# Two fused decoder layers on one core: setup of the second layer placed earlier on TensorE, rank products placed behind back products, and GpSimd's offset addition bound to VectorE's x update

## What was changed

Six edits. POOL's offset addition for tiles 6 and up in layer 0 also waits for `x_done` of the tile that DVE updates in the same body. PE's turn of `xt` stands ahead of the wait for `normed` (layer 0) and for the context transfer (layer 1) and has a semaphore of its own, `xt_turned`, on which ACT's `tT` copy waits; the `kT` copy keeps the old one. `ranks` stands behind the `back` that it stood ahead of. Layer 1's `setup` stands ahead of layer 0's last `back`. Its wait for ACT's copies stands at layer 1's attention, and the wait for layer 0's last results only at the first product that needs them. ACT makes one exponential of one column behind its setup copies.

```diff
+        exp_first = f.take(1)
...
+            a.xt_turned = both_layers("a_xt_turned", l, NB)
...                                                      ACT, setup, layer 1
+                    nc.scalar.activation(exp_first[0:T], c0[0:T], ACT.Exp)
...                                                      ACT, attention
-                        act.wait_ge(a.turned.sem, a.turned.at(b + 1))
+                        act.wait_ge(a.xt_turned.sem, a.xt_turned.at(b + 1))
                         if due(b):
                             act.wait_ge(a.q_done.sem, a.q_done.at(b))
                         nc.scalar.copy(a.tT, ps[:, 2, 0:KD * T].rearrange("p (k t) -> p k t", k=KD)
...
+                        act.wait_ge(a.turned.sem, a.turned.at(b + 1))
                         if due(b - 1):
                             act.wait_ge(a.scores_done.sem, a.scores_done.at(b - 1))
                         nc.scalar.copy(a.kT[:, v % 2], ps[:, 0:KD, 0:S]).then_inc(a.kT_ready.sem, 1)
...                                                      PE, setup, layer 1
-                    pe.wait_ge(a.setup_act.sem, a.setup_act.at(3))
             def attention(l):
                 a = A[l.n]
+                if l.n == 1:
+                    pe.wait_ge(a.setup_act.sem, a.setup_act.at(3))
...                                                      PE, attention
                         pe.wait_ge(a.xt_ready.sem, a.xt_ready.at(b + 1))
+                        for k in range(KD):
+                            ins = nc.tensor.transpose(ps[:, 2, k * T:(k + 1) * T], a.xt[0:T, v % 2, k * P:(k + 1) * P],
+                                                      ident[0:T, 0:T])
+                        ins.then_inc(a.xt_turned.sem, 1)
                         if l.n == 0:
                             pe.wait_ge(a.normed.sem, a.normed.at(b + 1))
                         if l.n == 1:
                             landed = a.raw_in[b % KV1]
                             pe.wait_ge(landed.sem, landed.at(32 * (b // KV1 + 1)))
-                        for k in range(KD):
-                            nc.tensor.transpose(ps[:, 2, k * T:(k + 1) * T], a.xt[0:T, v % 2, k * P:(k + 1) * P],
-                                                ident[0:T, 0:T])
...
                             if due(b):
                                 pe.wait_ge(a.xpart_read.sem, a.xpart_read.at(b))
+                            else:
+                                pe.wait_ge(B[0].shared_read.sem, B[0].shared_read.at(NB))
...                                                      PE, shared
                         chunk(l, g, c)
-                        if (g, c) == (1, 0):
-                            ranks(l)
                         if (g, c) == (l.early - 1, l.FC - 1):
                             return
                         back(l, *last)
+                        if (g, c) == (1, 0):
+                            ranks(l)
...                                                      PE, shared_late
+                if l.n == 0:
+                    pe.wait_ge(m.mid_ready.sem, m.mid_ready.at(NB // GT * l.FC))
+                    setup(LAYERS[1])
                 back(l, g, l.FC - 1)
...                                                      PE, main
+            setup(LAYERS[0])
             for l in LAYERS:
-                setup(l)
-                if l.n:
-                    pe.wait_ge(B[0].shared_read.sem, B[0].shared_read.at(NB))
                 attention(l)
...                                                      POOL, attention
                         pool.wait_ge(a.xt_ready.sem, a.xt_ready.at(b + 1))
+                        if l.n == 0 and b >= 6:
+                            pool.wait_ge(a.x_done.sem, a.x_done.at(b - 5))
                         g_.tensor_tensor(tile_of(xs, b), tile_of(xs, b), offset[0:T], ALU.add
```

## The computation

```python
x = x + tanh(g_xattn[0]) * _L0_xattn_ref(_layernorm(x), ctx, mask, ...)
x = x + tanh(g_ffn[0])   * _L0_ffn_ref(_layernorm(x), ...)   # top 1 of 8 experts, F = 704, and a shared expert
x = x + tanh(g_xattn[1]) * _L1_xattn_ref(_layernorm(x), ctx, ...)
x = x + tanh(g_ffn[1])   * _L1_ffn_ref(_layernorm(x), ...)   # top 2 of 8 experts, F = 512, and a shared expert
```

## Where the time went without the edit

| | |
|---|---|
| median of 3 runs | 849.15 us (847.15 to 849.22) |
| profiled execution | 847.85 us, of which the span from first to last instruction is 846.1 us |
| busy of the span | PE 96%, PEld 68%, DVE 45%, ACT 34%, POOL 20% |
| PE instructions | 3840 |
| chain that ended last | PE 74%, DVE 5%, DMA 2%, ACT 1% |

### Profiler output for the unedited kernel

How to read it: one execution, slowest core, us unless ns; L and a number is a source line. 1 busy time by engine, 2 the same in 40 slices (tenths; PEclk the granted TensorE clock), 3 DMA queues, 4 the chain that set the end, 5 groups by cost and what they waited for, 6 DMA issues and landing times.

```text
span 846.1 us, 12672 instructions
## 1 busy us (share of the span) xinstructions
PE 815.4 (96%) x3840; PEld 576.5 (68%) x3840; DVE 377.3 (45%) x1417; ACT 290.7 (34%) x689; POOL 170.3 (20%) x201
## 2 busy tenths in 40 slices
PE   7999999999999999999989999999999999999996
PEld 6777786666676766766668888865656666666653
DVE  3789988472222222222356666559421112112117
ACT  2677775331122222222134555532122222222220
POOL 4111101222012222211101111022213333332310
PEclk9999999999999999999999999999999999999999
DMA  7467568202100101010275473500101111111118
GB/s 199 117 191 198 181 189 310 94 0 104 31 26 29 35 26 38 26 32 13 78 194 195 161 243 131 172 24 1 31 23 41 50 44 45 50 44 43 45 36 251
DMA packets 51515, 79.15 MB, mean 94 GB/s; under 512 B 8086, under 2 KB 34204, under 8 KB 51452
## 3 DMA queue, kind: packets, MB, share of 16 engines
q1 hardware_dynamic: 25936, 37.91, 15.0%
q10 hardware_dynamic: 19612, 24.92, 9.0%
q0 software_dynamic: 5904, 15.51, 6.2%
HBM read 65.44 MB, written 12.88 MB: 93 GB/s over the span
## 4 chain that ended last, share of the span: by engine, by line
PE 74%; DVE 5%; DMA 2%; issue 1%; ACT 1%; SPq 0%; DVEq 0%; POOLq 0%; ACTq 0%
PE ps L1243 26%; PE ps L1265 14%; PE ps L1127 7%; PE ps L1157 6%; PE ps L1276 4%; PE ps L967 2%; PE ps L1087 2%; PE ps L1019 2%; PE ps L1048 2%; PE ps L1054 2%; PE ps L1219 1%; PE ps L1010 1%; DMA work<-returned 1%; PE ps L997 1%; PE ps L1095 1%
## 5 line engine op out<-in xcount | busy, mean ns | idle before, releaser
L1243 PE MATMUL ps<-expert_weights,work 128*128 x280 | 126.1, 593 | 0.3 <-issue 0.3
L1243 PE MATMUL ps<-expert_weights,layer_constants 128*128 x336 | 103.1, 460 | 0.4 <-issue 0.4
L1243 PEld LDWEIGHTS ps<-expert_weights,work 128*128 128x128 f32 x280 | 50.5, 190 | 50.8 <-issue 50.8
L1243 PEld LDWEIGHTS ps<-expert_weights,layer_constants 128*128 128x128 f32 x336 | 62.2, 190 | 31.9 <-issue 0.7
L1773 DVE TENSOR_TENSOR work<-work,ps 128x512 f32<-128x512 f32 x35 | 24.1, 687 | 131.5 <-PE ps L1243 131.5
L1265 PEld LDWEIGHTS ps<-expert_weights,work 128*128 128x128 f32 x280 | 53.1, 190 | 22.7 <-issue 17.3
L1265 PE MATMUL ps<-expert_weights,work 128*128 x280 | 66.2, 379 | 0.8 <-ACT work L869 0.8
L1858 POOL TENSOR_TENSOR x_stream<-x_stream,layer_constants 112x256 f32<-112x256 f32 x32 | 25.0, 780 | 196.5 <-DVE expert_weights L1435 185.8
L1915 POOL DMA_INDIRECT returned<-work,ints x35 | 34.5, 987 | 137.0 <-PE ps L1219 117.0
L1265 PE MATMUL ps<-expert_weights,xn_turned 128*128 x252 | 61.9, 387 | 0.0
L869 ACT COPY work<-ps 128x512 f32<-128x512 f32 x35 | 20.5, 586 | 107.1 <-PE ps L1276 107.1
(11 more groups left out here) (320 smaller groups left out, 1436.0 us busy)
## 6 DMA issues: line engine op xcount, KB each, us to landing
expert_weights<-in_L_ffn_W_dram ACTq DMA_DIRECT2D x24, 512.0 KB, 5.0
work<-in_ctx_dram SPq DMA_DIRECT2D x32, 336.0 KB
expert_weights<-in_L_ffn_w_eDF_dram ACTq DMA_DIRECT2D x8, 704.0 KB, 5.3
expert_weights<-in_L_ffn_w_eDF_dram SPq DMA_DIRECT2D x8, 704.0 KB, 8.9
xn_rows<-expert_weights ACTq DMA_DIRECT2D x32, 112.0 KB, 2.9
work<-returned SPq DMA_DIRECT2D x16, 224.0 KB, 5.1
expert_weights<-mask_rows SPq DMA_DIRECT2D x16, 164.1 KB, 3.8
expert_weights<-in_L_ffn_w_eFD_dram ACTq DMA_DIRECT2D x4, 640.0 KB, 7.4
```

What stands on the lines that cost most here:

```text
L1243: ins = mm(ps[:, 2 * half + h, 0:l.FH], m.gT[:, u % 2, k], w.rearrange("p a f -> p (a f)"), start=(k == 0), stop=(k == KD - 1))
```

## On the chip

Change in run time: -0.82%.

The changed kernel takes 840.83 us in the median of six runs (839.84 to 844.86); the kernel before, beside it, 848.62. The ratio is 0.9918 (95% interval 0.9896 to 0.9940). The forecast was 841.8, in a range of 838.0 to 846.0. The profile shows this execution and not the median one; the stages show what it lost and gained. The lines of the changed kernel are 2 to 11 higher; the text gives both numbers.

The account below looks back on a forecast made before the run. PE, busy 96% of the span, was taken as the bound, with DVE's chain setting the pace in layer 0's attention. Terms 1.2 + 2.8 + 2.9 - 0.8 + 0.6 = 6.7 gave 841.8 us, range 838.0 to 846.0.

Parts of the forecast that it names:

- POOL's addition, 2.8: Layer 0's attention: the addition put behind line 1444 takes 0.35 off DVE's chain in 8 bodies, 2.8 us gained.
- rival A: Layer 0's attention: the moved addition lands on line 1479 and 2.1 us go back, giving 843.9; chance 0.13.
- The 4.4 of the rule of full blocking: Layer 0's attention: gain if POOL's addition blocked line 1444 fully, 0.55 a body, 4.4 in all; not used.
- `xt` in layer 0, 1.2: Layer 0's first bodies: early turns remove PE waits worth 1.9, partly at half speed; 1.2 us gained, bounds 0.4 to 2.5.
- if the clock rises at the same moment of time as before: Layer 0's first bodies: assumed unchanged clock rise, so work done sooner runs at half speed and is worth half.
- A later rise: Layer 0's first bodies: the clock rising later there was named as a sign that the prediction is wrong.
- rival D: Start of layer 0: the clock rises two bodies later, costing 10 us and giving 851.8; chance 0.05.
- Between the layers, 2.9: Start of layer 1: four PE waits, 3.8, go, less 0.9 for a late first copy; 2.9 us gained, bounds 1.5 to 3.8.
- Ranks, layer 0, cost 0.8: Layer 0's ranks: the chunk behind them waits 0.6 for DVE's copies, later results add some; cost 0.6 to 1.0, taken 0.8.
- Ranks, layer 1, gain 0.6: Layer 1's dispatch: back products fill PE's 2.0 wait, but DVE's chain sets the end; 0.6 us gained, bounds -1.6 to +1.6.
- rival B: Layer 1's dispatch gains nothing and falls to half clock elsewhere; 0.6 becomes -1.6, giving 844.0; chance 0.12.
- up to 0.4 for better or worse: Layer 1's dispatch: effect of additions of POOL and DVE meeting in other places, up to 0.4 us either way.

Follow-up runs that it names:

- second profile: The changed kernel run once more without any edit, beside other follow-up kernels; median 841.37 us, 0.9923 of the kernel before.
- no_ranks: The changed kernel with the rank products back ahead of the back products in both layers, other edits kept; 839.34 us, 0.9893 of the kernel before.
- pool_only: The kernel before with one edit, the added wait of POOL's offset addition for x_done; 846.63 us, 0.9967 of the kernel before.
- turns_only: The kernel before with xt turned early, layer 1's setup placed early and the early exponential; 841.79 us, 0.9922 of the kernel before.

## Afterwards

### Why the prediction was right

The time was forecast 1.0 too high, inside the range, with the right sign. By terms it is less good: two terms were too small, two had more cost than I gave them, and these nearly cancel. That the sum came out so near is in part luck.

- *POOL's addition, 2.8*: right, mechanism and size. The stage gains 2.7 or 2.8 in each of the ten profiles with the edit, 0.0 in the two without. Line 1479 (1488) stays at 0.17, so rival A did not come; the addition ends 0.11 ahead of it. The 4.4 of the rule of full blocking did not come either, but the reason given, that the block isn't full, is doubtful (last section).
- *`xt` in layer 0, 1.2*: the mechanism was right in part, the size wrong. Of the waits the 1.5 fell to 0.3; the 0.6 stayed as 0.8 (1.2 in the second profile) before the context's turn. The step that failed is "if the clock rises at the same moment of time as before". It doesn't: in some executions it is up by 25 us and stays up (`no_ranks`), in others it falls back (the changed kernel's profiles). The gain is 0.3 to 3.9, median 3.0; even the upper bound of 2.5 was too low. A later rise was named as a sign of being wrong: in the changed kernel's first profile the last rise came at 34.5, 0.9 later than before, in the second at 32.6; rival D wanted two bodies, 10 us.
- *Between the layers, 2.9*: 3.1 to 3.6 in the nine profiles with all of it. The 0.9 by which the first copy comes late shows as a wait of 0.57. What I didn't see is that the pause of 1.71 can carry a half clock behind it (`pool_only`, +1.5); where that comes, removing the pause would be worth more.
- *Ranks, layer 0, cost 0.8*: 1.2 without a fall of the clock, 2.6 with one. The wait of the chunk is 0.78 instead of 0.6: from the end of DVE's second copy to the chunk it is 0.25, where I gave 0.1. In the two profiles without a fall the chunk starts 1.0 later behind the one ahead of it than before, and the next chunk 0.2 later behind it. I allowed for a fall of the clock behind a new wait in layer 1 only; that one can follow a wait of 0.78 I did not consider.
- *Ranks, layer 1, gain 0.6*: 0.1 without a fall of the clock, a loss of 1.4 to 1.5 in the two profiles of the changed kernel. This is rival B, near the price it named (1.6 lost), and the dispatch came out longer, which was named as a sign of being wrong. "PE then waits longer for DVE further down, some 2 us" was right: 2.4. DVE's first results do start 0.95 sooner, counted from the last query product, but the second ones only 0.14 sooner. In between POOL's additions meet other steps of DVE: three are 0.8 longer each (one is shown below), two that were met before are 0.8 shorter. So "up to 0.4 for better or worse" was too small; the net loss is 0.8.

So of the rivals B happened, beside a forecast whose other terms were larger. The sum by the second profile of the changed kernel is 2.4 + 2.8 - 1.2 + 3.1 - 1.4 = 5.7; its time was 842.6, and other executions of it reach 839.8. Both profiled executions are longer than the median of their runs, so the terms behind the measured 7.8 are not measured as such; a better start (up to 3.9) and no falls of the clock (1.4 each) would be enough, but no profile of the changed kernel shows that.

### What to carry to other kernels

A pause of the bounding engine should be priced twice: its own length, and the half clock that follows it in some executions, here 1.4 to 1.8 us for a pause of 0.8 to 2.4. The second price is paid only where this engine sets the end of the stage: behind the 2.0 wait of `no_ranks` the half clock cost nothing (the dispatch adds 0.1, as in `turns_only` without it), since PE waits for DVE's second results in any case. Moving work into such a pause pays only if the next wait on the same chain doesn't grow by as much; look for what the producer does just before the value that is waited for, and put the value first. And when instructions of two engines that lengthen each other meet at each body, a wait that lets them take turns can pay for itself, if the one that is moved fits into a gap.

### What the runs showed of the hardware

The granted clock in the stage table reads 1.00 in the first bodies of the kernel before, where products take nearly twice their later time (2.05 against 1.11). The first change on record in that trace is the rise at 33.6 us. So the table doesn't tell the clock ahead of its first recorded change; there durations tell it.

A DVE step that meets a POOL addition can be held until the addition is over, but for a first part. In layer 1's dispatch of the changed kernel:

```profile
573.04 1.13 POOL L1881 TENSOR_TENSOR expert_weights<-expert_weights 128x448 f32<-128x448 f32 x1 [5.30 <-ACT expert_weights L833]
```

```profile
573.26 0.93 DVE L1646 TENSOR_TENSOR work<-work 112x7 f32<-112x7 f32 x1
```

Seven elements in each partition take 0.93 and end at 574.19, 0.02 behind the addition's 574.17. The same step met no addition in the kernel before:

```profile
578.87 0.16 DVE L1637 TENSOR_TENSOR work<-work 112x7 f32<-112x7 f32 x1
```

There a larger step met one; it takes 0.29 where it meets none:

```profile
580.08 1.21 POOL L1870 TENSOR_TENSOR expert_weights<-expert_weights 128x448 f32<-128x448 f32 x1 [7.70 <-ACT expert_weights L829]
580.33 1.10 DVE L1648 TENSOR_TENSOR work<-work 112x128 f32<-112x128 f32 x1
```

It ends 0.14 behind the addition. Line 1444 ended 0.28 behind and takes 0.48 alone; line 1479 ended 0.02 behind and takes 0.17 alone. So however long a step was held, it ends behind the addition by its own time less 0.14 to 0.20; all steps that were lengthened in this way, some 270 in the thirteen profiles, lie between 0.13 and 0.21. The prediction read line 1444's end as a block that isn't full. These rows speak for another reading: a first part of 0.14 to 0.20 gets done, and the rest is held in full, which gives 0.55 - 0.20 = 0.35 for line 1444, as measured. With this part allowed for, the rule of the Trainium skill ("SBUF — State Buffer", section "Who interferes with whom"), that the other side blocks fully, agrees with all these rows.

Not every step is held. A step of the shape of line 1444 that reads one operand from `ps`, where PE leaves its products, takes its usual 0.48 beside an addition (the kernel before, layer 1):

```profile
439.81 0.73 POOL L1858 TENSOR_TENSOR x_stream<-x_stream,layer_constants 112x256 f32<-112x256 f32 x1 [5.46 <-DVE expert_weights L1435]
439.92 0.48 DVE L1520 SCALAR_TENSOR_TENSOR x_stream<-ps,fixed,x_stream 112x256 f32<-112x256 f32 x1
```
